# Moving a slot table beside the first convolutions, and regrouping PSUM banks in a two-layer Mamba, attention and mixture-of-experts kernel

**Trace summary.** One profiled execution on the slowest core, in us unless ns is written; L12 is line 12 of the kernel. 1 busy time (PEld: TensorE's weight loads), 2 busy tenths in 40 slices (PEclk: granted clock), 3 DMA queues, 4 the chain that ended last, 5 costly groups with the idle time before them and its releaser, 6 DMA issues. The chain is left out here.

```text
span 2209.2 us, 32764 instructions
## 1 busy us (share of the span) xinstructions
PE 1842.2 (83%) x10026; PEld 1235.0 (56%) x10026; DVE 1480.6 (67%) x2866; ACT 1004.9 (45%) x2291; POOL 453.8 (21%) x412
## 2 busy tenths in 40 slices
PE   5378898898888869899955694899989898989896
PEld 2246566566556559799942252464646464545453
DVE  5567877878788752122227685878787878787774
ACT  2031341331331312122202253878786879787875
POOL 2023314314314232422111202010111102020101
PEclk9578999899999979899977796999999999999999
DMA  4232121112112119555435295253333334333311
GB/s 166 68 125 70 64 76 57 66 57 85 57 66 85 48 68 320 192 184 174 166 94 190 85 250 162 56 98 75 90 86 80 92 77 87 77 87 77 85 22 20
DMA packets 143207, 225.53 MB, mean 102 GB/s; under 512 B 17661, under 2 KB 109439, under 8 KB 143072
## 3 DMA queue, kind: packets, MB, share of 16 engines
q1 hardware_dynamic: 123360, 178.90, 26.8%
q0 software_dynamic: 19712, 44.97, 8.2%
HBM read 173.74 MB, written 50.99 MB: 102 GB/s over the span
## 5 line engine op out<-in xcount | busy, mean ns | idle before, releaser
L2091 ACT ACTIVATE att_prob<-att_scores,att_shift 128x512 f32<-128x512 f32 x512 | 378.6, 740 | 36.4 <-DVE att_shift L2160 36.3
L2144 DVE TENSOR_SCALAR att_scores<-att_psS 128x1024 f32<-128x1024 f32 x256 | 312.3, 1220 | 97.7 <-PE att_psS L1973 54.8
L1983 PEld LDWEIGHTS att_psT<-ident,att_prob 128*128 128x128 f32 x2048 | 228.7, 141 | 261.0 <-ACT att_prob L2091 145.3
L2100 ACT COPY att_pT<-att_psT 128x512 f32<-128x512 f32 x512 | 301.9, 590 | 157.4 <-PE att_psT L1983 154.3
L1983 PE MATMUL att_psT<-ident,att_prob 128*128 128x128 f32 x2048 | 310.9, 279 | 73.5 <-ACT att_pT L2100 58.8
L2152 DVE CUSTOM_DVE_ANT_0 att_scores<-att_scores,first_decay 128x512 f32<-128x512 f32 x512 | 334.7, 682 | 0.0
L1973 PE MATMUL att_psS<-first_ks,first_qs 128*128 128x512 bf16 x512 | 155.2, 386 | 26.9 <-DVE att_scores L2144 13.7
L1377 PE MATMUL ffn_psH<-ffn_xT,ffn_w 128*128 128x128 f32 x1248 | 151.2, 280 | 6.6 <-issue 5.9
L1377 PEld LDWEIGHTS ffn_psH<-ffn_xT,ffn_w 128*128 128x128 f32 x1248 | 149.9, 197 | 11.3 <-issue 9.4
L1168 DVE TENSOR_TENSOR_SCAN mamba_L<-mamba_am,mamba_begin 128x1024 f32<-128x1024 f32 x64 | 146.4, 2309 | 13.0 <-PE mamba_psY L956 13.0
L1441 DVE TENSOR_SCALAR ffn_hT<-ffn_psH,ffn_b 128x128 f32<-128x128 f32 x156 | 44.2, 344 | 165.2 <-PE ffn_psH L1377 138.5
(11 more groups left out here) (277 smaller groups left out, 2903.7 us busy)
## 6 DMA issues: line engine op xcount, KB each, us to landing
ffn_w<-in_w SPq DMA_DIRECT2D x39, 1024.0 KB
mamba_am<-a_rows SPq DMA_DIRECT2D x64, 512.0 KB, 3.9
first_qs<-q_parts SPq DMA_DIRECT2D x256, 64.0 KB
first_ks<-k_parts SPq DMA_DIRECT2D x256, 64.0 KB
xn<-xn_all SPq DMA_DIRECT2D x16, 512.0 KB, 5.7
ffn_w<-in_w POOLq DMA_DIRECT2D x8, 1024.0 KB, 6.1
att_w<-in_inter POOLq DMA_DIRECT2D x7, 1024.0 KB, 6.5
att_w<-in_outer POOLq DMA_DIRECT2D x7, 1024.0 KB
```

Source lines behind the costliest of these rows:

```text
L1983: mm = nc.tensor.transpose(ps[:, k * P:(k + 1) * P], prob[:, n % NP, k * P:(k + 1) * P], C.ident[:])
L2091: nc.scalar.activation(prob[:, n % NP], scores[:, n % NCL], ACT.Exp, bias=shift[:, h % 2, t:t + 1], accum_out=total[:, octet % 2, t, j, i: ...
L2100: nc.scalar.copy(pT[:, h % HEADS_T, :, t * P:(t + 1) * P], bank_of("turn", n)[:].rearrange("p (k q) -> p k q", k=CPB)).then_inc(pT_ready, 1)
L2144: vec.tensor_scalar(scores[:, at:at + 2], psS[p % 2][:], -CLAMP, CLAMP, ALU.max, ALU.min).then_inc(clipped, 1)
```

**Timings so far.**

| what | us |
|---|---|
| median of three runs | 2195.45 |
| the profiled execution's own time | 2210.93 |
| its span | 2209.2 |
| TensorE busy in the span | 1842.2 (83%) |
| VectorE busy | 1480.6 (67%) |
| ScalarE busy | 1004.9 (45%) |
| start of the time-steps block / of the Mamba block | 70.9 / 109.6 |
| three one-hot row quarters (VectorE) ahead of the last time-step operations | 3.50 |
| the projection's last DMA issue / the first score | 1333.5 / 1342.9 |
| the attention block, first score to the end | 1342.9 to 2209.2 |

**Computes.**

```python
xn = _layernorm(x)
x = x + _L0_attn_ref(xn, ...) + _L0_ffn_ref(xn, ...)   # Mamba-like scan, and 8 experts, each token to one
xn = _layernorm(x)
x = x + _L1_attn_ref(xn, ...) + _L1_ffn_ref(xn, ...)   # attention, and top-2 of 8 experts with capacity 512
return x
# layer 1 attention, 16 heads of 16:
scores = clip(einsum('bhqd,bhkd->bhqk', qh, kh) * scale, -CLAMP, CLAMP)
scores = clip(scores * decay, -CLAMP, CLAMP)
attn = softmax(scores)
out = einsum('bhqk,bhkd->bhqd', attn, vh) @ Wo
# layer 1 experts: seven real ones with a capacity of 512 rows, the eighth passes x through
combined = zeros.at[used_idx].add(out); combined += x * noop_weight
```

**Patch.** Four parts. (1) The first table is made in the `mamba` block instead of `time_steps`: two quarters of its matmuls ahead of the first two convolutions, two behind them; the block's first loads are reordered, and the convolutions wait for their own weights alone. (2) In `project` the first three groups are read back in halves, in batches 2 to 7, instead of whole in batches 4 to 6. (3) In attention the scores go through three PSUM banks, one tile each, instead of two pairs of banks, and are clipped tile by tile; the shared banks are three instead of two. (4) For the last batch the rows so far in the output are loaded, added on VectorE, and stored in four parts, instead of one DMA that adds in DRAM.

```diff
-    def multiply(self, nc, pe, ps):
-        pe.wait_ge(self.in_column, self.picks * self.values)
-        for k in range(self.picks):
-            for t in range(NT):
...
+    def multiply(self, nc, pe, ps, k, quarter):
+        if k == 0 and quarter == 0:
+            pe.wait_ge(self.in_column, self.picks * self.values)
+        pe.wait_ge(self.in_row, k * 4 + quarter + 1)
+        for t in range(quarter * self.QUARTER, (quarter + 1) * self.QUARTER):
...
 # time_steps
-                table.multiply(nc, pe, psP[:])
-                table.columns_hot(nc, dve, choice, 0)
-                table.rows_hot(nc, dve, choice, 0, 0)
-                for q in range(1, 4):
-                    table.rows_hot(nc, dve, choice, 0, q)
-                table.take(nc, dve, psP, places)
 # mamba, tensor
-                pe.wait_ge(weights_in, 8 * 16)
-                pe.wait_ge(padded, 1)
-                pe.wait_ge(diag_ready, DI // P)
-                pe.wait_ge(wout_ready, DI // P)
+                for q in range(2):
+                    table.multiply(nc, pe, psP, 0, q)
+                pe.wait_ge(conv_in, 3 * 16)
...
                 for n in range(2):
                     conv(0, n)
+                for q in range(2, 4):
+                    table.multiply(nc, pe, psP, 0, q)
+                pe.wait_ge(weights_in, 5 * 16)
+                pe.wait_ge(diag_ready, DI // P)
+                pe.wait_ge(wout_ready, DI // P)
 # mamba, vector
-                dve.wait_ge(weights_in, 8 * 16)
-                dve.wait_ge(begun, 3)
+                table.columns_hot(nc, dve, choice, 0)
+                for q in range(4):
+                    table.rows_hot(nc, dve, choice, 0, q)
+                dve.wait_ge(conv_in, 3 * 16)
...
+                own_weights()
+                table.take(nc, dve, psP, places)
 # project
-                    if 0 <= b - BATCH // 2 < first.SLOTS:
-                        first.load_group(sp, b - BATCH // 2)
+                    if 0 <= b - 2 < 2 * first.SLOTS:
+                        of, half = divmod(b - 2, 2)
+                        first.load_group(sp, of, range(half * 4, half * 4 + 4))
 # attend_and_experts
-        psS = [s.psum(f"psS{j}", [P, 2, SEQ]) for j in range(2)]
-        psT = [s.psum(f"psT{j}", [P, SEQ]) for j in range(2)]
+        psS = [s.psum(f"psS{j}", [P, SEQ]) for j in range(NS)]
+        psT = [s.psum(f"psT{j}", [P, SEQ]) for j in range(NT_BANKS)]
...
-            return psT[use_of[kind, i] % 2]
+            return psT[use_of[kind, i] % NT_BANKS]
...
-            u = use_of[kind, i] - 2
+            u = use_of[kind, i] - NT_BANKS
...
-                    if n % 2 == 0 and 0 <= n + SCORE < N:
+                    if 0 <= n + SCORE < N:
                         score(n + SCORE)
-                        score(n + SCORE + 1)
...
-                    vec.tensor_scalar(scores[:, at:at + 2], psS[p % 2][:], -CLAMP, CLAMP, ALU.max, ALU.min).then_inc(clipped, 1)
+                    vec.tensor_scalar(scores[:, n % NCL], psS[n % NS][:], -CLAMP, CLAMP, ALU.max, ALU.min).then_inc(clipped, 1)
...
+                end = BATCH - 1
+                sp.wait_ge(sums_added, end * 16)
+                sp.wait_ge(y_added, L1_EXPERTS * RT * 16)
+                sp.dma_start(sums[:, BATCH % 2], out_d[end * SEQ:BATCH * SEQ, :].rearrange("(c p) d -> p c d", p=P)).then_inc(last_in, 16)
+                for t in range(CPB):
+                    sp.wait_ge(last_ready, t + 1)
+                    row = end * SEQ + t * P
+                    sp.dma_start(out_d[row:row + P, :], sums[:, end % 2, t]).then_inc(last_stored, 16)
...
+                    if b == BATCH - 1:
+                        dve.wait_ge(out_ready, tile + 1)
+                        dve.wait_ge(last_in, 16)
+                        vec.tensor_tensor(sums[:, b % 2, t], sums[:, b % 2, t], sums[:, BATCH % 2, t], ALU.add).then_inc(last_ready, 1)
```

More of the change, by code:

```diff
@@ L345, with count @@
     QUARTER = NT // 4
-    def count_and_scale(self, nc, pool, choice):
+    def count(self, nc, pool):
         nc.gpsimd.iota(self.row_i[:], pattern=[[1, P]], base=0, channel_multiplier=0).then_inc(self.counted, 1)
@@ L353, in count_and_scale, with scale @@
         nc.gpsimd.tensor_copy(self.token[:], self.token_i[:]).then_inc(self.counted, 1)
+    def scale(self, nc, pool, choice):
         pool.wait_ge(self.counted, 4)
@@ L373, in rows_hot @@
                                 choice.row[k][:, q:q + self.QUARTER].unsqueeze(2).to_broadcast(part), ALU.is_equal).then_inc(self.in_row, 1)
-    def multiply(self, nc, pe, ps):
-        pe.wait_ge(self.in_column, self.picks * self.values)
-        for k in range(self.picks):
-            for t in range(NT):
[L379 to L383, removed]
+    def multiply(self, nc, pe, ps, k, quarter):
[3 more added lines that the diff above has]
+        for t in range(quarter * self.QUARTER, (quarter + 1) * self.QUARTER):
+            mm = nc.tensor.matmul(ps, self.hot_row[:, k, t], self.valued[:, k, t].rearrange("p v c -> p (v c)"),
+                                  start=(k == 0 and t == 0), stop=(k == self.picks - 1 and t == NT - 1), skip_group_check=True)
+        if k == self.picks - 1 and quarter == 3:
+            mm.then_inc(self.tabled, 1)
     def take(self, nc, dve, ps, places):
@@ L567, in _, with time_steps @@
                         split(k)
-def time_steps(nc, C, logits, dt_bias_bc, a_log_bc, dt, a, a_rows_d, choice, places):
+def time_steps(nc, C, logits, dt_bias_bc, a_log_bc, dt, a, a_rows_d):
     N2 = 2 * NH
@@ L598, in time_steps @@
         psA = s.psum("psA", [P, NT // PER, P])
-        psP = s.psum("psP", [P, L0_TILES])
-        table = Places(s, "table", 1, L0_TILES, 1)
         with nc.Block() as block:
-            @block.gpsimd
-            def _(pool):
-                table.count_and_scale(nc, pool, choice)
             @block.sync
@@ L664, in _, with mamba @@
                                        op0=ALU.mult, op1=ALU.mult).then_inc(a_ready, 1)
-                table.take(nc, dve, psP, places)
-def mamba(nc, C, xT_d, x_d, w, dt, a, a_rows_d, out_d):
+def mamba(nc, C, xT_d, x_d, w, dt, a, a_rows_d, out_d, choice, places):
     Z_AT = 0
@@ L738, in mamba @@
         tri = [C.before, C.after]
+        table = Places(s, "table", 1, L0_TILES, 1)
+        psP = psG[:, 0:L0_TILES]
+        conv_in = s.sem("conv_in")
         weights_in = s.sem("weights_in")
@@ L805, in _ @@
             def _(sp):
-                sp.dma_start(w_in[:], w["in_T"].rearrange("(k p) n -> p k n", p=P)[:, :, 0:DI + CONV]).then_inc(weights_in, 16)
+                sp.dma_start(w_in[:], w["in_T"].rearrange("(k p) n -> p k n", p=P)[:, :, 0:DI + CONV]).then_inc(conv_in, 16)
+                sp.dma_start(xT[:], xT_d[:, 0:SEQ].rearrange("(k p) t -> p k t", p=P)).then_inc(xT_in, 16)
+                sp.dma_start(taps[:], w["taps"]).then_inc(conv_in, 16)
+                sp.dma_start(conv_b[:], w["conv_b"]).then_inc(conv_in, 16)
                 sp.dma_start(w_out[:], w["out_T"].rearrange("(k p) n -> p k n", p=P)).then_inc(weights_in, 16)
@@ L809, in _ @@
                 sp.dma_start(w_fcd[:], w["fcd_T"].rearrange("(k p) n -> p k n", p=P)).then_inc(weights_in, 16)
-                sp.dma_start(taps[:], w["taps"]).then_inc(weights_in, 16)
-                sp.dma_start(conv_b[:], w["conv_b"]).then_inc(weights_in, 16)
                 sp.dma_start(d_bc[:], w["d_bc"]).then_inc(weights_in, 16)
@@ L830, in _ @@
                         sp.wait_ge(bank_ready, (i - 1) * USES + BT_AT)
-                    sp.dma_start(xT[:], xT_d[:, i * SEQ:(i + 1) * SEQ].rearrange("(k p) t -> p k t", p=P)).then_inc(xT_in, 16)
+                        sp.dma_start(xT[:], xT_d[:, i * SEQ:(i + 1) * SEQ].rearrange("(k p) t -> p k t", p=P)).then_inc(xT_in, 16)
                     if i == 0:
@@ L1006, in _ @@
             def _(act):
-                act.wait_ge(weights_in, 8 * 16)
+                act.wait_ge(conv_in, 3 * 16)
+                act.wait_ge(padded, 1)
                 with act.Fori(0, BATCH) as i:
@@ L1077, in _ @@
             def _(pool):
+                table.count(nc, pool)
                 nc.gpsimd.memset(xc[:, :, 0:1], 0.0)
@@ L1081, in _ @@
                 nc.gpsimd.memset(am[:, :, 1 + NH * P:], 0.0).then_inc(padded, 1)
+                table.scale(nc, pool, choice)
                 nc.gpsimd.memset(begin[:], 0.0).then_inc(begun, 1)
@@ L1126, in _, with own_weights @@
                 v = nc.vector
-                dve.wait_ge(weights_in, 8 * 16)
-                dve.wait_ge(begun, 3)
-                for m in range(DI // P):
-                    v.tensor_scalar(d_diag[:, m], C.ident[:], d_col[:, m:m + 1], None, ALU.mult).then_inc(diag_ready, 1)
-                    v.tensor_scalar(w_out[:, m], w_out[:, m], norm_w[:, m:m + 1], None, ALU.mult).then_inc(wout_ready, 1)
+                table.columns_hot(nc, dve, choice, 0)
+                for q in range(4):
+                    table.rows_hot(nc, dve, choice, 0, q)
+                dve.wait_ge(conv_in, 3 * 16)
```

(54 more changed lines are left out.)

**After the run.** Faster: a run takes 2.5% less time than it did.

The changed kernel takes 2143.24 us (median of 4 runs, 2135.69 to 2147.46) against 2196.38 us before (4 runs, 2194.64 to 2198.13): ratio 0.9754, 95% interval 0.9723 to 0.9785, so 53 us or 2.5% faster.

The account below looks back on a forecast made before the run. The prediction took TensorE to bound attention, with gaps from engines in lockstep, and something else to set the pace in each place. Terms 11 + 5 + 6 + 22 = 44 us, taken as 42, gave 2153 us, between 2125 and 2181.

Parts of the forecast that it names:

- Attention: In attention, a third shared bank lets TensorE run one tile further ahead; half its 45.7 us of waits go, 22 us.
- Clips tile by tile instead of in pairs: In attention, single clips in place of 256 pairs add 15 us to VectorE, which has room.
- The feared reversal: In attention, VectorE holds TensorE up after every expert job, losing 51 us, ending near 2224 us; chance of slower 0.04.
- The table: Between time steps and Mamba: block starts about 16 us earlier, 5 us charged for unhidden work, net 11 us gained.
- The projection: In the projection, halves take away most of ScalarE's 7.14 us wait for a store queued behind sixteen loads, 5 us.
- The end: At the kernel's end, a last store of a quarter of the bytes lands in 4 to 5 us, 6 us gained.

**Why the prediction was right, and where a term was off.**

The forecast was 2153 us, 42 us faster; measured were 2143 us, 53 us faster. The main cause of the gain is the third PSUM bank through which TensorE hands its transposed tiles to ScalarE in attention; close behind comes the first slot table's new place, beside the first convolutions. With two of these shared banks instead of three, all else as changed, the kernel took 2166.25 us, 23 us more than 2143.24; with the table back in the time-steps block it took 2159.93, 16.7 us more. Reading the first groups of queries and keys back whole and later cost 6 us (2149.23). Adding the last batch in DRAM by one DMA took 2144.19, which the times can't tell from the changed kernel, and lengthened the end of the trace by 7.5 us. Set against the kernel before beside each, undoing attention (pairs and two shared banks), the table, the halves and the last batch, one at a time, raises the ratio by 0.0086, 0.0086, 0.0042 and 0.0026. Together that is 0.0240 of the 0.0246 gained. Each ratio has an interval of 0.002 to 0.003 to either side, and the changed kernel's own stands in all four differences, so that closeness is in part chance. That the parts hardly touch one another is seen in the traces: with the table, the last batch or the halves undone, the stretch from first to last score took 809.2, 809.2 and 810.7 us, against 809.0 in the changed kernel.

- **Attention, forecast 22 us: the cause and the size were right, the reasoning for the size was not.** It was read from 45.7 us of TensorE's waits for ScalarE to empty a shared bank, half of which should go. They fell to 22.1 us, and the stretch from first to last score from 830.6 to 809.0 us. It is the bank and not the tile-by-tile scores: with those scores kept and two shared banks the stretch took 832.2 us, with a fourth score bank 831.8 us, with the old pairs 830.4 us. Not foreseen was that 21.5 us of waits for the same copies would appear at the multiplication by the values, where there had been 1.6, so that all of these waits together fell from 47.3 to 43.6 us only. Over the stretch TensorE's idle time fell by 9.5 us and its busy time by 12.0, for the same matmuls; ScalarE's idle time fell by 18.9. The rows show what the bank does behind one expert job of 3.6 us: with two banks TensorE transposes three tiles and then keeps to ScalarE's pace of 1.19 us per tile, with three it starts the fourth tile 0.6 us sooner, and ScalarE waits 1.21 us behind the job instead of 1.83. That the stretch shrank by just half of the 45.7 us is luck.
- **Clips tile by tile instead of in pairs, forecast 15 us more on VectorE and no cost: right within what was measured.** The group of clips grew from 312.3 to 348.7 us, 36 us, but these durations overlap in the trace; all of VectorE grew by 13.1 us in the stretch. With two shared banks, single clips made the stretch 1.8 us longer than pairs (832.2 and 830.4). With three shared banks pairs were not tried. The feared reversal, in which VectorE holds TensorE up behind every expert job, shows as 8.3 us of waits in 20 places.
- **The table, forecast 11 us: mis-sized, measured 16 to 17.** It was the sum of a block that starts 16 us earlier less 5 us for work in the new block. The block started 19.5 us earlier (90.03 instead of 109.57), and from there to the first taps it took 22.4 us instead of 19.2, a charge of 3.3 and not 5. Two things had been left out. VectorE's chain in the time steps shortened by 7.8 us (its last operation starts at 84.31 instead of 92.12, 0.6 of it from an earlier start of the block) and not by 5. And the second half of the table took 3.66 us and not 7, because TensorE's granted clock was at 1.00 there and at 0.50 in the first half.
- **The projection, forecast 5 us: mis-sized, measured 6 to 9**, 7.4 in the trace. The forecast took most of one wait of 7.14 us, of ScalarE for the store of the queries. It was one of two; together they were 12.9 us before and 5.7 after.
- **The end, the last batch stored in parts, forecast 6 us: 7.0 to 7.5 in the traces.** From the start of the last output row's result on VectorE to the end it is 4.1 us, against 11.1 in the kernel before and 11.6 in the changed kernel with the old ending. The times don't resolve it: that run's median is 1 us above the changed kernel's.

So the four causes that the forecast named are the four that the runs show. Attention's size came out by luck, the table's term was short by 5 us and the projection's by 1 to 4, the end's by 1 to 2, and the forecast had been set 2 us under its own sum of 44. Together they make up about the 11 us by which the kernel was faster than forecast.

**What to carry to other kernels.**

Where engines run fixed orders and one of them has rare long jobs, count the buffers between the two that are tied: a third PSUM bank on TensorE's way to ScalarE gave 23 us of 832, while a fourth on its way to VectorE, beside two on the way to ScalarE, gave 0.4. The sum of the waits named after a buffer doesn't tell what a further buffer is worth: here it fell by 3.7 us while the stretch fell by 21.6. A bank taken from one handover and given to another is free only if the first was slack, and a run with the bank left unused tells the two apart. Work that stands alone at the end of a block can be laid beside the next block's loads: here the next block started 19.5 us earlier and gave only 3.3 of it back. And when one profiled execution is longer than the timed ones, compare by stages before crediting a change with the difference.

**What the runs showed of the hardware.**

**VectorE's operations were held up beside a GpSimd product.** In the time steps before, a `tensor_scalar` of 128x512 that takes 0.43 us elsewhere took 2.51 us, while GpSimd was at its product:

```profile
76.61 3.12 POOL L359 TENSOR_TENSOR steps_table_valued<-steps_table_hot_column,steps_table_token 128x1248 f32<-128x1248 f32 x1 [4.85 <-DVE steps_table_hot_column L365]
77.50 2.51 DVE L648 TENSOR_SCALAR steps_w<-steps_u 128x512 f32<-128x512 f32 x1
```

In the kernel after the conflict has moved along with the table: the four one-hot row quarters took 7.61 us there instead of 4 times 1.22, with the same 3.12 us of GpSimd (92.53 to 95.65 us) beside them:

```profile
92.30 7.61 DVE L374 TENSOR_TENSOR mamba_table_hot_row<-mamba_table_row,row 128x1024 f32<-128x1024 f32 x4
```

The Trainium skill, "SBUF — State Buffer", section "SBUF: two separate sides", has the port pair that the two engines share as "an exclusive lock, not a bandwidth split", taken by a GpSimd operation and by a VectorE operation in a 2-port mode or, against a GpSimd operation that reads SBUF, one with two SBUF inputs. Both rows agree with it: the `tensor_scalar` lost 2.1 us, and GpSimd's product had 2.23 us left when it started; the four quarters lost 2.7 us of the product's 3.12.

**A busy TensorE stayed at the low clock.** Windows of the kernel before, with the old table:

```profile
93.78:107.50 13.72, 13.71 (x65) 13.56 (x64) 0.00 (x0) 0.59 (x1) 0.00 (x0) 0.50 0.07 19
```

and of the kernel after, with its two halves and the convolutions between:

```profile
95.70:102.50 6.80, 6.79 (x32) 6.79 (x33) 5.75 (x10) 0.00 (x0) 5.01 (x3) 0.50 1.09 364
102.50:105.00 2.50, 2.50 (x5) 1.21 (x5) 0.39 (x2) 0.00 (x0) 0.00 (x0) 0.50 1.02 390
105.00:107.30 2.30, 2.30 (x6) 0.95 (x5) 0.00 (x0) 0.78 (x1) 0.00 (x0) 0.98 0.36 116
107.30:111.00 3.70, 3.70 (x34) 3.67 (x33) 0.00 (x0) 0.78 (x1) 0.00 (x0) 1.00 0.01 4
```

The granted clock is the third number from the end. Through 13.7 us of matmuls 39 columns wide without a gap it stayed at 0.50, which is 1.2 GHz. In the kernel after it was at 0.50 through the first half of the table and the first convolution matmuls, by 105.0 us it had risen to 2.4 GHz, and the second half of the same table took 3.66 us instead of 7.04. (In the kernel before, the first convolutions ran from 121.2 to 127.3 us at 0.50.) The Trainium skill, "TensorE: Matmul & The Clock Gate", section "Part 1: The HAM clock gate (the "warmup" mystery)", states that sustained activity releases the throttle. In the first of these windows TensorE was busy for 13.71 of 13.72 us and the throttle stayed, so the row goes against that sentence, and the measurement decides. So half of the table behind the convolutions is cheaper by its clock as well as by its place.

**The adding DMA at the end took longer than the small plain stores.** After 512 KB were given to one adding DMA from GpSimd's queue at 2198.89 us, the span ended 10.3 us later; the last of four plain stores of 128 KB had landed 3.6 us after the VectorE operation that released it began. The Trainium skill, "DMA: Bandwidth & Descriptors", section "SWDGE vs HWDGE vs iDMA", ties accumulation to GpSimd's software queue; that is what the old ending used, and how much of the 10.3 us is the queue, the size or the addition was not taken apart.
